# Expert layers on tokens sorted by expert, with indirect transfers

**Profiler page.** One profiled execution on the slowest core, in us unless ns is written; L12 is line 12 of the kernel. 1 busy time (PEld: TensorE's weight loads), 2 busy tenths in 40 slices (PEclk: granted clock), 3 DMA queues, 4 the chain that ended last, 5 costly groups with the idle time before them and its releaser, 6 DMA issues.

```text
span 1609.3 us, 23717 instructions
## 1 busy us (share of the span) xinstructions
PE 1442.7 (90%) x8498; PEld 937.0 (58%) x8498; DVE 1011.4 (63%) x3022; ACT 908.3 (56%) x1719; POOL 118.3 (7%) x172
## 2 busy tenths in 40 slices
PE   3667899899999799999999798989999898999996
PEld 2234345586568555685467534545788655544896
DVE  6544698446871787547864486778344688886413
ACT  1124356647676477546555424777655576777542
POOL 1001001100010000100010100100000121000000
PEclk9768999999899899999989997999999999999998
DMA  6442342010100110001521062210001111100000
GB/s 154 125 114 44 104 139 65 2 25 17 29 11 1 45 25 11 6 21 29 159 68 42 16 181 69 58 25 16 1 1 26 25 26 30 35 16 6 1 1 14
DMA packets 52692, 71.71 MB, mean 45 GB/s; under 512 B 13648, under 2 KB 20192, under 8 KB 52576
## 3 DMA queue, kind: packets, MB, share of 16 engines
q1 hardware_dynamic: 52320, 70.19, 16.8%
q0 software_dynamic: 256, 0.00, 0.0%
HBM read 32.42 MB, written 17.83 MB: 31 GB/s over the span
## 4 chain that ended last, share of the span: by engine, by line
PE 68%; DVE 9%; DMA 7%; ACT 7%; issue 2%; SPq 2%; POOL 1%; POOLq 0%; DVEq 0%; ACTq 0%
PE ps L1009 13%; PE ps L942 13%; PE ps L960 10%; PE ps L925 10%; PE ps L880 3%; PE ps L999 3%; PE ps L1001 3%; PE ps L1000 3%; ACT wide L1065 3%; ACT k_ops L1089 3%; PE ps L857 3%; DMA k_ops<-lat_dram 3%; DMA q_lat<-m_rows 2%; PE ps L873 2%; PE ps L865 1%
## 5 line engine op out<-in xcount | busy, mean ns | idle before, releaser
L1065 ACT ACTIVATE wide<-ps 128x512 f32<-128x512 f32 (+3 forms) x1024 | 472.5, 525 | 235.9 <-PE ps L942 230.9
L1222 DVE TENSOR_REDUCE nmax<-ps 128x1 f32<-128x512 f32 x512 | 329.4, 686 | 51.1 <-PE ps L925 49.0
L925 PE MATMUL ps<-k_ops,q_x 96*128 96x512 f32 (+3 forms) x768 | 301.4, 415 | 15.1 <-ACT k_ops L1089 8.3
L942 PE MATMUL ps<-q_x,k_ops 128*128 128x512 f32 (+3 forms) x768 | 300.9, 419 | 7.5 <-DVE q_x L1251 3.9
L1225 DVE CUSTOM_DVE_ANT_0 ps<-ps,cst 128x256 f32<-128x256 f32 (+3 forms) x512 | 245.0, 508 | 75.3 <-PE ps L925 71.7
L1115 ACT ACTIVATE wide<-ps,be_sb 128x512 f32<-128x512 f32 x256 | 167.8, 689 | 153.6 <-PE ps L1001 149.9
L1009 PE MATMUL ps<-we_sb,wide 128*128 128x128 f32 x2048 | 241.5, 277 | 6.0 <-ACT wide L1115 5.7
L1009 PEld LDWEIGHTS ps<-we_sb,wide 128*128 128x128 f32 x2048 | 237.3, 193 | 16.0 <-ACT wide L1115 10.8
L960 PE MATMUL ps<-wide,va 128*9 128x512 f32 (+3 forms) x2048 | 230.1, 523 | 16.0 <-POOL wide L824 12.6
L942 PEld LDWEIGHTS ps<-q_x,k_ops 128*128 128x128 f32 x768 | 144.3, 193 | 129.8 <-ACT wide L1065 32.0
L1343 DVE SCALAR_TENSOR_TENSOR ctxs<-ps,gates,ctxs 128x128 f32<-128x128 f32 x256 | 72.1, 345 | 225.6 <-PE ps L1009 225.6
(11 more groups left out here) (162 smaller groups left out, 1346.0 us busy)
## 6 DMA issues: line engine op xcount, KB each, us to landing
lat_dram<-split_qk SPq DMA_DIRECT2D x64, 256.0 KB, 2.7
q_lat<-lat_dram SPq DMA_DIRECT2D x48, 256.0 KB, 4.0
k_ops<-lat_dram SPq DMA_DIRECT2D x48, 256.0 KB, 6.0
q_x<-split_qk SPq DMA_DIRECT2D x144, 64.0 KB, 2.0
k_all<-split_qk SPq DMA_DIRECT2D x144, 64.0 KB, 2.0
wide<-L_ffn_We_dram SPq DMA_DIRECT2D x1, 2048.0 KB, 10.9
xs<-L_attn_a_x_dram SPq DMA_DIRECT2D x4, 256.0 KB, 2.8
q_lat<-m_rows SPq DMA_DIRECT2D x16, 64.0 KB
```

The costliest lines, as they stand in the source:

```text
L925: pe.matmul(bank[:, 0:n], q[:, qt * P:(qt + 1) * P], k[:, 0:n], start=True, stop=True, skip_group_check=True)\
L942: pe.matmul(bank[:, lo:T], k[:, kt * P:(kt + 1) * P], q[:, lo:T], start=True, stop=True, skip_group_check=True)\
L1065: act.activation(wide[:, slot, j, lo:T], bank_of(*name)[:, lo:T], ACT.Exp, scale=scale).then_inc(st_done, 1)
L1222: dve.tensor_reduce(low, scores, AX.X, ALU.max, negate=True).then_inc(sm_done, 1)
```

**Starting point.**

| what | us |
|---|---|
| median of 3 runs (1608.74 to 1612.61) | 1611.94 |
| the profiled execution's own time | 1611.09 |
| its span | 1609.3 |
| TensorE busy | 1442.7 |
| VectorE busy | 1011.4 |
| ScalarE busy | 908.3 |
| GpSimd busy | 118.3 |

**Reference program.**

```python
def _L0_ffn_ref(x, Wq, Wk, Wv, Wo, bo, Wr, We1, be1, We2, be2, ln1_g, ln1_b, ln2_g, ln2_b):
    B, S, D, H, F, E = (2, 128, 128, 16, 512, 8)
    ...
    out1 = _layernorm(x + attn_out, ln1_g, ln1_b)
    router_probs = jax.nn.softmax(out1 @ Wr, axis=-1)
    top_g, top_i = jax.lax.top_k(router_probs, 2)
    top_g = jax.nn.softmax(top_g, axis=-1)
    acc = jnp.zeros_like(out1)
    for e in range(E):
        sel = top_i == e
        msk = jnp.any(sel, axis=-1)[..., None].astype(out1.dtype)
        h = jax.nn.gelu(out1 * msk @ We1[e] + be1[e], approximate=False)
        o = h @ We2[e] + be2[e]
        gate = jnp.sum(top_g * sel.astype(top_g.dtype), axis=-1, keepdims=True)
        acc = acc + o * gate
    return _layernorm(out1 + acc, ln2_g, ln2_b)
x = L0_attn_a_x
x = x + _L0_attn_a_ref(_layernorm(x, axis=-1), ...)
x = x + _L0_ffn_ref(_layernorm(x, axis=-1), ...)
x = x + _L0_attn_b_ref(_layernorm(x, axis=-1), ...)
x = x + _L0_ffn_ref(_layernorm(x, axis=-1), ...)
```

**Patch.** After the router, each layer counts the tokens of every expert, gives each (token, choice) pair a row in a list sorted by expert, in which every expert begins at a multiple of 128, and derives which expert each of at most 15 tiles of 128 rows belongs to. GpSimd scatters the normed rows of a sequence to that list in device memory by 8 indirect transfers of 128 rows of 512 bytes. The tiles are read back in batches of four, transposed by TensorE, and go through one expert each, whose weights and bias (128 rows of 4112 bytes) the transfer queue fetches by an index in a register, into one of five buffers. The results go to a second list in device memory, and GpSimd gathers each token's two rows by 8 indirect transfers; VectorE adds them times their gates. Both matrices are used in float32. The splitting of the first weights and the on-chip copy of all weights are gone; the lists are filled with zeros once at the start. The scheduler's tuned numbers (`LEAD`, `GRAIN`, `SWITCH`, `SOON`) are new too. The diff, cut to its core:

```diff
+TOP = 2
+
+TILES = (TOP * T + E * (P - 1)) // P
+BATCHES = -(-TILES // QT)
+SORTED = TILES * P
+W_COLS = 2 * FC * P + FC
...
+ISSUE_W = 1300
+SEND = 1200
+LANDED = {"rows": 3800, "w": 5000, "back": 2450, "send": 2500, "take": 2500, "put": 2450, "lift": 2000, "move": 4800, "keys": 1500, "load": 3300, "store": 2000}
...
-        add("act", ("split", *here), 480, ("act", ("zT", *here)))
-        add("dve", ("split", *here), 602, ("act", ("split", *here)))
...
-        add("dve", ("top", *here), 1620, ("act", ("rt", *here)))
+        add("dve", ("top", *here), 2100, ("act", ("rt", *here)))
         add("act", ("top", *here), 120, ("dve", ("top", *here)))
-        add("dve", ("gate", *here), 1600, ("act", ("top", *here)))
+        add("pe", ("rank", *here), 1000, ("dve", ("top", *here)))
+        add("dve", ("rank", *here), 1900, ("pe", ("rank", *here)))
+        add("pool", ("send", *here), TOP * QT * SEND, ("dve", ("rank", *here)))
+        add("dve", ("gate", *here), 1200, ("act", ("top", *here)))
         add("pe", ("gT", *here), TURN, ("dve", ("gate", *here)))
         add("act", ("gT", *here), 480, ("pe", ("gT", *here)))
         add("pe", ("be2", *here), ROWS, ("act", ("gT", *here)))
         add("dve", ("be2", *here), 1340, ("pe", ("be2", *here)))
-        for e in range(E):
-            for ch in range(FC):
-                h = ("h", s, L, e, ch)
-                k = FC * e + ch - 1
-                add("pe", h, 3 * 228, ("dve", ("split", *here)), ("pe", ("h", s, L, k // FC, k % FC)) if k >= 0 else None)
-                add("act", h, 575, ("pe", h), ("act", ("h", s, L, k // FC, k % FC)) if k >= 0 else None)
-            o = ("o", s, L, e)
-            add("pe", o, 3600, ("act", h), ("pe", ("o", s, L, e - 1)) if e else None)
-            add("dve", o, 1060, ("pe", o), ("dve", ("o", s, L, e - 1) if e else ("be2", *here)))
-        add("dve", ("sum", *here), 1450, ("dve", o))
+        for i in range(TILES):
+            q, h, o = i // QT, ("h", s, L, i), ("o", s, L, i)
+            if i % QT == 0:
+                add("sp", ("rows", s, L, q), ISSUE, ("pool", ("send", *here)),
+                    ("pe", ("zt", s, L, q - 2)) if q > 1 else None)
+                add("pe", ("zt", s, L, q), TURN, ("sp", ("rows", s, L, q)))
+                add("act", ("zt", s, L, q), 480, ("pe", ("zt", s, L, q)),
+                    ("pe", ("h", s, L, QT * (q - 1) - 1)) if q > 1 else None)
+            add("sp", ("w", s, L, i), ISSUE_W, ("dve", ("rank", *here)))
+            add("pe", h, 4 * 225, ("sp", ("w", s, L, i)), ("act", ("zt", s, L, q)),
+                ("pe", ("h", s, L, i - 1)) if i else None)
+            add("act", h, 4 * 190, ("pe", h), ("act", ("h", s, L, i - 1)) if i else None)
+            add("pe", o, 4 * 225, ("act", h), ("pe", ("o", s, L, i - 1)) if i else None)
+            if i % QT == QT - 1 or i == TILES - 1:
+                add("act", ("o", s, L, q), 480, ("pe", o), ("sp", ("back", s, L, q - 2)) if q > 1 else None)
+                add("sp", ("back", s, L, q), ISSUE, ("act", ("o", s, L, q)))
+        add("pool", ("take", *here), TOP * QT * SEND, *(("sp", ("back", s, L, q)) for q in range(BATCHES)))
+        add("dve", ("comb", *here), 2120, ("pool", ("take", *here)), ("dve", ("be2", *here)), ("dve", ("gate", *here)))
+        add("dve", ("sum", *here), 1450, ("dve", ("comb", *here)))
...
-        we1_parts = sb("we1_parts", [P, 2, E, FC * P], F32R)
-        we2_sb = sb("we2_sb", [P, E, FC, P])
-        be1_sb = sb("be1_sb", [P, E * FC])
+        w_exp = sb("w_exp", [P, Plan.W_SLOTS, W_COLS])
+        hid = sb("hid", [P, Plan.W_SLOTS, FC * P])
+        z_rows = sb("z_rows", [P, 2, 2, QT, P])
+        o_rows = sb("o_rows", [P, 2, T])
...
+        z_dram = [nc.dram_tensor(f"z_dram{b}", (SORTED, P), F32).ap() for b in range(2)]
+        o_dram = [nc.dram_tensor(f"o_dram{b}", (SORTED, P), F32).ap() for b in range(2)]
...
-                sp.dma_start(we1_raw, we1.rearrange("e d f -> d e f")).then_inc(we1_in, 16)
...
+                sp.wait_ge(prep_dve, 1)
+                for b in range(2):
+                    sp.dma_start(z_dram[b].rearrange("(t p) d -> p t d", p=P),
+                                 zeros.rearrange("p (t d) -> p t d", d=P)).then_inc(zeroed, 16)
+                sp.wait_ge(zeroed, 32)
...
-                act.wait_ge(we1_in, 16)
-                act.copy(we1_parts[:, 0].rearrange("p e n -> p (e n)"), we1_raw).then_inc(we1_high, 1)
...
-                dve.wait_ge(we1_high, 1)
-                step(dve.tensor_tensor(we1_parts[:, 1].rearrange("p e n -> p (e n)"), we1_raw,
-                                       we1_parts[:, 0].rearrange("p e n -> p (e n)").bitcast(F32), ALU.subtract))
...
+        def taken_rows(b):
+
+            return q_x[:, b].rearrange("p a n -> p (a n)").bitcast(F32)
+
+        def out_rows(b, q, n):
+
+            return (o_rows if q % 2 else os_)[:, b, 0:n * P]
+
+        def batch(q):
+
+            return min(QT, TILES - QT * q)
...
+                    elif what == "w":
+
+                        slot, before = PLAN.slot["o", s, L, g], PLAN.before["o", s, L, g]
+                        sp.wait_ge(ranked, count("ranks", "rank", s, L))
+                        if before:
+                            sp.wait_ge(o_full, count("outs", *before))
+                        e = sp.value_load(tile_of[0:1, b, g:g + 1], min_val=0, max_val=E - 1)
+                        sp.dma_start(w_exp[:, slot, :], experts[bass.ds(e, 1)].rearrange("a p n -> (a p) n"))\
+                            .then_inc(w_in[slot], 16)
+                    elif what == "rows":
+
+                        sp.wait_ge(sent[b], 16 * TOP * QT * (moe(s, L) + 1))
+                        if g > 1:
+                            sp.wait_ge(st_full, count("scores", "zt", s, L, g - 2))
+                        n = batch(g)
+                        sp.dma_start(z_rows[:, b, g % 2, 0:n],
+                                     z_dram[b][T * g:T * g + n * P].rearrange("(t p) d -> p t d", p=P))\
+                            .then_inc(rows_in[b][g % 2], 16)
+                    elif what == "back":
+
+                        n = batch(g)
+                        sp.wait_ge(out_copied, count("o_copies", "o", s, L, g))
+                        sp.dma_start(o_dram[b][T * g:T * g + n * P].rearrange("(t p) d -> p t d", p=P),
+                                     out_rows(b, g, n).rearrange("p (t d) -> p t d", d=P)).then_inc(back[b][g % 2], 16)
...
+                    if what == "send":
+
+                        pool.wait_ge(ranked, count("ranks", "rank", s, L))
+                        for n in range(TOP):
+                            for t in range(QT):
+                                row = row_of[:, b, QT * n + t:QT * n + t + 1]
+                                pool.indirect_dma_start(z_dram[b], bass.IndirectOffsetOnAxis(ap=row, axis=0),
+                                                        ys[:, b, t, :], None).then_inc(sent[b], 16)
+                    if what == "take":
+
+                        for n in range(2):
+                            pool.wait_ge(back[b][n], 16 * BATCHES // 2 * (moe(s, L) + 1))
+                        for n in range(TOP * QT):
+                            row = row_of[:, b, n:n + 1]
+                            pool.indirect_dma_start(taken_rows(b)[:, n * P:(n + 1) * P], None, o_dram[b],
+                                                    bass.IndirectOffsetOnAxis(ap=row, axis=0)).then_inc(taken[b], 16)
...
+                    elif what == "rank":
+
+                        if due := new(picked, count("tops", "top", s, L)):
+                            pe.wait_ge(picked, due)
+                        bank = open_bank(*name)
+                        picks = lg[:, b, 5]
+                        for t in range(QT):
+                            pe.matmul(bank[:, QT * E:(QT + 1) * E], c("ones"), picks[:, t, :],
+                                      start=(t == 0), stop=(t == QT - 1), skip_group_check=True)
+                        ins = pe.matmul(bank[:, 0:QT * E], c("earlier"), picks.rearrange("p t e -> p (t e)"),
+                                        start=True, stop=False, skip_group_check=True)
+                        for t in range(QT - 1):
+                            ins = pe.matmul(bank[:, (t + 1) * E:QT * E], c("ones"),
+                                            picks[:, t:t + 1, :].broadcast_to([P, QT - 1 - t, E]),
+                                            start=False, stop=(t == QT - 2), skip_group_check=True)
+                        ins.then_inc(misc_full, 1)
+                    elif what == "zt":
+
+                        q = name[3]
+                        if due := new(rows_in[b][q % 2], 16 * (BATCHES // 2 * moe(s, L) + q // 2 + 1)):
+                            pe.wait_ge(rows_in[b][q % 2], due)
+                        bank = open_bank(*name)
+                        for t in range(batch(q)):
```

(148 more changed lines are left out.)

149 lines of the change are left out of this document (92 added, 57 removed).

**After the run.** New time over old: 1.031, so slower.

The changed kernel takes 1660.26 us as the median of 4 runs (1656.52 to 1667.01), against 1612.22 us before (also of 4; one more than the table of the kernel before has): a ratio of 1.031, 95% interval 1.027 to 1.035. It is slower, where 1482 us were forecast.

What follows compares the result with a forecast made beforehand. TensorE was taken to bound the kernel: its work falls by 173 us to about 1270, plus 167 idle gives 1437; 1437 + 25 + 15 - 5 + 10 = 1482 us, range 1430 to 1565.

Steps and rivals of the forecast that it cites:

- 173 us less TensorE work: Expert layers: 408 us of matmul calls become 214 us of tiles, 13 of transposes and 8 of rank matmuls.
- 45 us added for waits and start: Whole kernel, added to 1437 us: 25 last-layer latency, 15 weight fetches, minus 5 at the start, 10 for lumps.
- With the old 167 us of idle time: TensorE over the whole kernel: about 1270 us of work plus unchanged idle time would give 1437 us.
- Another sequence's work covers it except in the last layer: Expert layers: 16 to 24 us of serial scatter and gather latency each, hidden except about 25 us in the last.
- a forecast 1 to 1.5: GpSimd's scatters and gathers: us of engine time for each transfer of 128 separate rows, 16 transfers a layer.
- 15 us were forecast for fetches that are slower than the tiles: Expert tiles: a 514 KB weight fetch takes 2.7 us against TensorE's 1.8 a tile, showing as 15 us at the tail.
- 5 forecast for the start: Kernel start: leaving out the split of the first weights gives back about 5 us.
- the 10 allowed for lumps: GpSimd's queue, which also holds the causal cuts, and the issuing queue: 10 us added for lumps.
- The way to a slower kernel that was named: GpSimd: indirect transfers of 3 us or more occupy it 384 us, delaying cuts and moves; about 1650 us; slower, chance 0.09.

**Why the prediction was wrong.**

The forecast was 1482 us, from 173 us less TensorE work, idle time kept at 167 us, and 45 us added for waits and start. Measured were 1660.26 us against 1612.22, ratio 1.031 (1.027 to 1.035).

**The main cause.** The matmuls that went were worth about half of their time, and what came in their place cost more than that. With about as much expert work taken from TensorE in the old kernel and nothing added (177 us less by its calls, 153 by the count at full clock), the time was 1538.7 us, ratio 0.952: a gain of 0.048, 77 us. The changed kernel does nearly the same amount of TensorE work (1217 us counted at full clock, 1222 in that run) and lies 0.079, about 127 us, higher. Cutting away the transfers that its tiles wait for, the scatter and gather, seven eighths of the weight traffic and the read-back of the sorted rows, brought it from 1.031 to 0.989, 68 us; leaving out the scatter and gather alone brought 0.027 (44 us), small fetches alone 0.014 (22 us). The remaining 0.037, about 59 us, stays without these transfers. In the profiled executions of the two runs, 47 us apart, it is 45 us more taken by the lower clock, 12 us more idle time and 10 us less work. What brings it, the new layer's order or its other work, is not shown.

**The size of TensorE's saving was right.** 173 us were forecast, 158 went at full clock.

**"With the old 167 us of idle time" was the step that failed.** It took TensorE, busy 90% of the span, for the one limit. But at most two sequences share the buffers, and each attention is a chain of score matmul, maximum, exponential and transfer. The expert matmuls, which need nothing but each other and Gelu, stood between the links of the other sequence's chain. Taking 177 us of them out of the old kernel raised idle time from 167 to 228 us; in the changed kernel it is 297 us. TensorE's waits for the maxima of the attention were 11 us before, 16 in that run and 42 in the changed kernel, with its transfers or without. And taking 160 us more out of the changed kernel gave 0.021, 33 us. The scheduler's own plan, with guessed durations and the new waits in it, had lost most of the gain already: it ends after 1445 us before and 1419 after (its code in the kernel file gives both), 26 us less for 173 us of matmuls.

**The clock was not in the sum.** Time at the lower granted clock (1.2 GHz) rose from 179 to 399 us, and by the count of half a microsecond for each busy one it stretched TensorE's busy time by 73 us more than before. In the 32 us behind each router TensorE was 98% busy before and 79% after, and the lower clock in these stretches rose from 15 to 124 us; with less expert work in the old kernel it was 51 us. In the changed kernel with a quarter of the expert matmuls it was 611 us over the span: there TensorE gave back in speed a good part of what it was spared in work.

**"Another sequence's work covers it except in the last layer" was wrong too.** The price of a transfer was right: GpSimd was held 0.96 us by each (median) with 0.30 us between, 1.26 us against a forecast 1 to 1.5, or 20 us a layer. What failed is the cover. A layer took 81 to 128 us from router to combined output where it had taken 70 to 104, and leaving out the 128 transfers gained 44 us, not 25. The landings had no term of their own: the scatter landed after 4.7 us (median), the gather after 2.6. (The Trainium skill, page "DMA: Bandwidth & Descriptors", section "Anatomy of one DMA — SWDGE (gpsimd) path", fits 2.0 us plus the bytes divided by 436e3 for a transfer on GpSimd's path, which gives an estimate of 2.2 us for 64 KB. The gather is near that, the scatter twice it; here the measurement decides.)

**The weights.** 15 us were forecast for fetches that are slower than the tiles; fetches of 64 KB in place of 514 gained 22. The mechanism was another one: TensorE waited 1.9 us for weights in all, but writes of results landed 5.4 us after their issue among the large fetches, and 2.6 us among the small ones, and every gather waits for such a write. That this delay is the whole of the 22 us is not shown.

**The small terms.** The first router came 7 us earlier than before, against 5 forecast for the start. TensorE's waits for causal cuts rose from 12.6 to 23.7 us, about the 10 allowed for lumps. The way to a slower kernel that was named, 3 us or more of GpSimd for one transfer, did not happen; the kernel became slower by another way.

**What stays open.** How the last 59 us divide between the order, which puts a layer's first tile 28 to 43 us behind its router, and the new work of the layer (ranks on VectorE, small Gelus, copies). A new order for the kernel without transfers, made with the same tuned numbers, took 1661.6 us in place of 1594.9 (ratio 1.031 for 0.989), so the attempt moved the whole schedule and not this one thing. Whether the lower clock causes part of the loss or only goes with it isn't separated either, though in the profiled executions it takes 45 of the 47 us between the two runs: making each score matmul three times behind the routers, about 71 us of work, cost about 61 us and took the lower clock there only from 124 to 101 us.

**What to carry to other kernels.**

Work off the busiest engine is worth its time only where nothing else is waited for: before counting it, ask what the engine will do in its place, stretch by stretch, and measure the upper bound by leaving that work out with nothing added; here it was 77 of 177 us. In this kernel, sorting the rows through device memory put the matmuls that had filled gaps behind a chain of some ten short waits (ranks, scatter, read-back, turning, tiles, write, gather), and with two sequences in flight the gaps were no longer filled. Where a scheduler plans the order, read how much earlier its own plan ends: here it was 26 us for 173 us of matmuls. Where an order is tuned by search, compare changes in a frozen order, as a new one alone can move the time by several per cent.

**What the runs showed of the hardware beyond that.**

- An indirect transfer of 128 rows of 512 bytes held GpSimd 0.96 us (median; 944 to 1035 ns for the gathers, 954 to 1424 for the scatters), and eight in a row took 10 us.
- In the changed kernel the scattering transfers landed after 3.0 to 6.3 us, the gathering ones after 2.4 to 5.9 us.
- Writes of 256 KB from on-chip to device memory, issued from the same queue as the weight fetches, landed after 5.4 us (median) among fetches of 514 KB and 2.6 us among fetches of 64 KB.
- Taking 160 us of matmuls out of the changed kernel lengthened TensorE's time at 1.2 GHz by 212 us, so that its busy time fell by 86 us only.
